# Second expert layer: W2 over the cross attention's buffers, three of its blocks loaded early, row factors reordered

**Profile.** How to read it: one execution, slowest core, us unless ns; L and a number is a source line. 1 busy time by engine, 2 the same in 40 slices (tenths; PEclk the granted TensorE clock), 3 DMA queues, 4 the chain that set the end, 5 groups by cost and what they waited for, 6 DMA issues and landing times. The chain is left out here.

```text
span 1050.1 us, 17011 instructions
## 1 busy us (share of the span) xinstructions
PE 842.2 (80%) x4784; PEld 683.3 (65%) x4784; DVE 651.2 (62%) x1845; ACT 398.7 (38%) x1078; POOL 376.2 (36%) x416
## 2 busy tenths in 40 slices
PE   0775777724889988999934999993399999999995
PEld 0544434413535556999933888882399999999995
DVE  5884888896658785876645788876333343343331
ACT  2432112104853324666613555431143434434331
POOL 7673000000112226766324453303443443444421
PEclk9996555556999988999975999996599999999998
DMA  7004122411262002565734665216511111111100
GB/s 232 15 22 103 38 55 53 61 26 35 92 272 118 1 1 78 180 185 167 150 107 134 224 221 201 61 41 246 176 30 34 42 37 37 42 36 38 40 18 21
DMA packets 61726, 96.38 MB, mean 92 GB/s; under 512 B 18671, under 2 KB 50096, under 8 KB 60426
## 3 DMA queue, kind: packets, MB, share of 16 engines
q1 hardware_dynamic: 37543, 61.60, 17.8%
q0 software_dynamic: 10688, 29.27, 10.1%
q10 hardware_dynamic: 13408, 4.47, 1.9%
HBM read 63.81 MB, written 28.66 MB: 88 GB/s over the span
## 5 line engine op out<-in xcount | busy, mean ns | idle before, releaser
L1982 PEld LDWEIGHTS f_bank<-f_xT,ctx_sb 128*128 128x128 f32 x1248 | 147.6, 194 | 4.0 <-issue 2.2
L1982 PE MATMUL f_bank<-f_xT,ctx_sb 128*128 128x128 f32 x1248 | 148.0, 278 | 1.6 <-ACT f_xT L1918 1.6
L1997 PE MATMUL f_bank<-f_w,ctx_sb 128*128 x624 | 141.0, 380 | 0.0
L1997 PEld LDWEIGHTS f_bank<-f_w,ctx_sb 128*128 128x128 f32 x624 | 115.8, 190 | 14.0
L2082 DVE TENSOR_TENSOR xres<-f_bank,f_b 128x256 f32<-128x256 f32 x39 | 16.6, 425 | 168.6 <-PE f_bank L1997 168.6
L1918 ACT ACTIVATE f_xT<-f_bank,f_lgb 128x128 f32<-128x128 f32 x78 | 31.5, 453 | 175.4 <-PE f_bank L1970 175.4
L1382 POOL DMA_INDIRECT rows<-ys,slot x64 | 65.3, 1020 | 88.0 <-DVE xres L1562 44.4
L1872 POOL DMA_INDIRECT out<-xres,f_row_out x39 | 39.2, 1004 | 156.2 <-DVE xres L2085 156.2
L1081 PEld LDWEIGHTS e_bank<-e_buf,e_xT 128*128 128x128 f32 x640 | 76.4, 196 | 1.0
L1081 PE MATMUL e_bank<-e_buf,e_xT 128*128 128x128 f32 x640 | 76.4, 279 | 0.0
L851 POOL DMA_INDIRECT rows<-xn,e_gidx x56 | 55.0, 983 | 26.1 <-issue 14.0
(11 more groups left out here) (358 smaller groups left out, 1797.0 us busy)
## 6 DMA issues: line engine op xcount, KB each, us to landing
ys<-e_arena SPq DMA_DIRECT2D x20, 512.0 KB, 3.6
l_w<-in_l_w SPq DMA_DIRECT2D x8, 1024.0 KB, 10.2
f_w<-in_l_w SPq DMA_DIRECT2D x4, 2048.0 KB, 15.9
xres<-in_x SPq DMA_DIRECT2D x4, 1024.0 KB, 9.5
e_w<-in_w SPq DMA_DIRECT2D x1, 4096.0 KB, 13.7
xr<-xres SPq DMA_DIRECT2D x8, 512.0 KB, 3.4
xn<-rows SPq DMA_DIRECT2D x6, 512.0 KB, 2.9
e_w<-in_w SPq DMA_DIRECT2D x1, 2048.0 KB, 17.5
```

What stands on the lines that cost most here:

```text
L1982: ins = pe.matmul(bank[4 * u + f // 4][:, (f % 4) * P:(f % 4 + 1) * P], w1_now[:, kb, f * P:(f + 1) * P], xT[u][:, kb, :], start=(kb == 0) ...
L1997: ins = pe.matmul(bank[4 * u + RES][:, 0:D], hT[u][:, f, :], flat2(flat2b(w2[:, f:f + 1, bass.ds(e, 1), :])), start=(f == 0), stop=(f == F ...
```

**Timings so far.**

| what | us |
|---|---|
| median of 3 runs (lowest to highest) | 1056.19 (1055.11 to 2193.43) |
| profiled execution, its own time | 1051.95 |
| its span | 1050.1 |
| TensorE matmul busy | 842.2 (80%) |
| VectorE busy | 651.2 (62%) |
| ScalarE busy | 398.7 (38%) |
| GpSimd busy | 376.2 (36%) |
| mean granted TensorE clock | 0.869 of full speed |

**Reference program.**

```python
def _L1_xattn_ref(hc, hq, w_sim, b_sim, W_qv, b_qv):      # 16 batches, hq has 77 rows
    Sim = (hc @ w1)[:, :, None] + (hq @ w2)[:, None, :] + einsum('bid,bjd->bij', hc * w3, hq) + b_sim[0]
    hq_hat = einsum('bij,bjd->bid', softmax(Sim, axis=2), hq)
    Batt = softmax(max(Sim, axis=2), axis=1)
    hc_hat = broadcast_to(einsum('bi,bid->bd', Batt, hc)[:, None, :], hc.shape)
    return concatenate([hc, hq_hat, hc * hq_hat, hc * hc_hat], -1) @ W_qv + b_qv

def _L1_ffn_ref(x, centroids, ln_g, ln_b, w1, b1, w2, b2):  # E = 8, D = 256, F = 1024
    aff = x @ centroids.T
    assign = argmax(aff, axis=1)
    order = argsort(assign); xs = x[order]; es = assign[order]
    alpha = sigmoid(take_along_axis(aff[order], es[:, None], axis=1))
    for e in range(8):
        h = relu(_layernorm(xs, ln_g[e], ln_b[e]) @ w1[e].T + b1[e])
        ye = xs + h @ w2[e].T + b2[e]
        y = y + where((es == e)[:, None], ye, 0.0)
    return (alpha * y + (1.0 - alpha) * xs)[argsort(order)]

x = x + _L1_xattn_ref(_layernorm(x), ctx, ...)
x = x + _L1_ffn_ref(_layernorm(x), ...)
```

**Patch.**

- W2's buffer is made before the cross attention, and the attention's larger buffers are cut from it. When the attention has used the first of them up, three of W2's eight blocks (3 MB) are loaded, ahead of the last two pairs' writes in the same queue. The other five blocks are issued first thing in the last layer.
- The broadcast of b2 is issued only when the table of factors has landed in DRAM.
- The helper that assigns slots drops a memset, a copy and a subtraction from its chain, and can run another operation in its middle. The last layer's first rstd reciprocal goes there.
- Two further reciprocals of the factors move ahead of the one-hot tables, and the last one (side) stands before the third table instead of behind it.

```diff
+W2_FIRST = 3
...
-def assign_slots(dve, chain, r, ohs, slots, ne, rank_ps, tot_ps, s_mask, s_rank):
+def assign_slots(dve, chain, r, ohs, slots, ne, rank_ps, tot_ps, s_mask, s_rank, aside=None):
...
+    chain(dve.memset(ex[:, 0:1], 0.0))
     dve.wait_ge(s_rank, 1)
     chain(dve.tensor_copy(totE.rearrange("p e t -> p t e"), tot_ps))
-    flat, cumf = totE.rearrange("p e t -> p (e t)"), cum.rearrange("p e t -> p (e t)")
-    chain(dve.tensor_tensor_scan(cumf, flat, flat, 0.0, ALU.add, ALU.max))
-    chain(dve.memset(sst[:, 0:1], 0.0))
-    chain(dve.tensor_copy(sst[:, 1:ne + 1], cum[:, :, NT - 1]))
-    chain(dve.tensor_tensor(cnt, sst[:, 1:ne + 1], sst[:, 0:ne], ALU.subtract))
+    flat, n = totE.rearrange("p e t -> p (e t)"), ne * NT
+    chain(dve.tensor_tensor_scan(ex[:, 1:n + 1], flat, flat, 0.0, ALU.add, ALU.max))
+    cum = ex[:, 0:n].rearrange("p (e t) -> p e t", e=ne)
+    first, end = cum[:, :, 0], ex[:, 1:n + 1].rearrange("p (e t) -> p e t", e=ne)[:, :, NT - 1]
+    chain(dve.tensor_tensor(cnt, end, first, ALU.subtract))
...
     chain(dve.tensor_tensor_scan(tend, tl, tl, 0.0, ALU.add, ALU.max))
+    if aside:
+        aside()
     chain(dve.tensor_tensor(delta, tend, tl, ALU.subtract))
-    chain(dve.scalar_tensor_tensor(delta, delta, float(P), sst[:, 0:ne], ALU.mult, ALU.subtract))
-    chain(dve.tensor_tensor(cumf, cumf, flat, ALU.subtract))
+    chain(dve.scalar_tensor_tensor(delta, delta, float(P), first, ALU.mult, ALU.subtract))
...
+        l1_w2 = sb(late, "l1_w2", [P, FB, E1, D])
...
+        mem, used = k["l1_w2"][:, :, :, :].rearrange("p f e d -> p (f e d)"), [0]
+        def carve(n):
+            used[0] += n
+            return mem[:, used[0] - n:used[0]]
+        qmod = carve(B * KD * C).rearrange("p (b k c) -> p b k c", b=B, k=KD)
+        brow = carve(B * C).rearrange("p (b c) -> p b c", b=B)
+        cval = carve(B * XW).rearrange("p (b n) -> p b n", b=B)
+        wqv = carve(3 * KD * XW).rearrange("p (j k n) -> p j k n", j=3, k=KD)
...
             for p in range(E1 // 2, NP):
+                if p == NP - 2:
+                    sp.wait_ge(q["sim"], B)
+                    sp.wait_ge(q["adr"], B)
+                    sp.wait_ge(q["out"], 9)
+                    sp.dma_start(k["l1_w2"][:, 0:W2_FIRST, :, :], a["l1_w2"][:, 0:W2_FIRST, :, :]).then_inc(k["s_w2"], 16)
                 rows_out(p)
...
         def _(sp):
+            for f in range(W2_FIRST, FB):
+                sp.dma_start(w2[:, f:f + 1, :, :], a["l1_w2"][:, f:f + 1, :, :]).then_inc(s_w2, 16)
             for dst, name in ((b1[:, :, :], "b1"), (lgb[:, :, :], "lgb")):
                 sp.dma_start(dst, a[name]).then_inc(w_in, 16)
+            sp.wait_ge(q["side_out"], 16)
             sp.dma_start(b2[:, :, :].rearrange("p e n -> p (e n)"), a["L1_ffn_b2"].rearrange("e n -> (e n)").partition_broadcast(P)).then_inc(w_in, 16)
-            for c in range(4):
-                sp.dma_start(w2[:, 2 * c:2 * c + 2, :, :], a["l1_w2"][:, 2 * c:2 * c + 2, :, :]).then_inc(s_w2, 16)
...
+            def first_spread():
+                dve.wait_ge(q["part"], REFINED)
+                dve.reciprocal(rstd[:, :], tt).then_inc(q["recip"], 1)
             assign_slots(dve, chain, r, (oh,), [slot[:, :]], NE,
...
-                         q["slot"], q["rank"])
-            dve.wait_ge(q["part"], REFINED)
-            dve.reciprocal(rstd[:, :], tt).then_inc(q["recip"], 1)
+                         q["slot"], q["rank"], first_spread)
+            dve.wait_ge(q["root2"], 1)
+            dve.reciprocal(tt, t0).then_inc(q["recip"], 1)
...
             dve.tensor_tensor(hi_hot, lohi[:, 1, :].unsqueeze(2).to_broadcast([P, NT, NTL1]),
                               cst[:, C_IOTA:C_IOTA + NTL1].unsqueeze(1).to_broadcast([P, NT, NTL1]), ALU.is_equal).then_inc(q["hot_e"], 1)
+            dve.wait_ge(q["part"], REFINED2)
+            dve.reciprocal(t0, tt).then_inc(q["recip"], 1)
...
-            dve.wait_ge(q["root2"], 1)
-            dve.reciprocal(tt, t0).then_inc(q["recip"], 1)
             low_bits(0)
             low_bits(1)
-            dve.wait_ge(q["part"], REFINED2)
-            dve.reciprocal(t0, tt).then_inc(q["recip"], 1)
-            low_bits(2)
             dve.wait_ge(q["part"], ALL_PARTS)
             dve.reciprocal(side[:, :, 4], alpha).then_inc(q["side"], 1)
+            low_bits(2)
             low_bits(3)
```

More of the change, by code:

```diff
@@ L98, in pick_first_max @@
     chain(dve.tensor_tensor(oh, rev.unsqueeze(1).to_broadcast([P, nt, ne]), wide(t1), ALU.is_equal))
-def assign_slots(dve, chain, r, ohs, slots, ne, rank_ps, tot_ps, s_mask, s_rank):
-    totE, cum, sst, cnt, ti, tl, tend, delta, red = (r[n] for n in (
-        "totE", "cum", "sst", "cnt", "ti", "tl", "tend", "delta", "red"))
-    t3 = r["t3"]
+def assign_slots(dve, chain, r, ohs, slots, ne, rank_ps, tot_ps, s_mask, s_rank, aside=None):
+    totE, ex, cnt, ti, tl, tend, delta, red, t3 = (r[n] for n in ("totE", "ex", "cnt", "ti", "tl", "tend", "delta", "red", "t3"))
     if len(ohs) == 2:
@@ L121, in assign_slots @@
     chain(dve.tensor_tensor_scan(tend, tl, tl, 0.0, ALU.add, ALU.max))
+    if aside:
+        aside()
     chain(dve.tensor_tensor(delta, tend, tl, ALU.subtract))
-    chain(dve.scalar_tensor_tensor(delta, delta, float(P), sst[:, 0:ne], ALU.mult, ALU.subtract))
-    chain(dve.tensor_tensor(cumf, cumf, flat, ALU.subtract))
+    chain(dve.scalar_tensor_tensor(delta, delta, float(P), first, ALU.mult, ALU.subtract))
     chain(dve.tensor_tensor(cum, cum, delta.unsqueeze(2).to_broadcast([P, ne, NT]), ALU.add))
     chain(dve.tensor_tensor(t3, rank_ps, cum.rearrange("p e t -> p t e"), ALU.add))
+    by_t = flat.rearrange("p (t e) -> p t e", e=ne)
     for oh, slot in zip(ohs, slots):
-        chain(dve.tensor_tensor(totE.rearrange("p e t -> p (e t)").rearrange("p (t e) -> p t e", e=ne), oh, t3, ALU.mult))
-        chain(dve.tensor_reduce(red, totE.rearrange("p e t -> p (e t)").rearrange("p (t e) -> p t e", e=ne), AX.X, ALU.add))
+        chain(dve.tensor_tensor(by_t, oh, t3, ALU.mult))
+        chain(dve.tensor_reduce(red, by_t, AX.X, ALU.add))
         chain(dve.tensor_copy(slot, red))
@@ L265, in build @@
         l1_w1 = sb(late, "l1_w1", [P, KD, E1, F1])
-        s_w1 = sem("s_w1")
+        l1_w2 = sb(late, "l1_w2", [P, FB, E1, D])
+        s_w1, s_w2 = sem("s_w1"), sem("s_w2")
         gscore = sb(late, "l1_gscore", [P, NT, 2 * E1])
@@ L747, in phase_moe0 @@
         r = {"totE": mask.rearrange("p t e -> p (t e)").rearrange("p (e t) -> p e t", e=NE), "t3": t3, "mask": mask,
-             "cum": scb.rearrange("p t e -> p (t e)").rearrange("p (e t) -> p e t", e=NE), "sst": sb(ctx, "e_sst", [P, NE + 1])[:, :],
+             "ex": ebuf[:, 0:NE * NT + 1],
              "ti": sb(ctx, "e_ti", [P, NE], I32)[:, :], "red": small[:, 2, 0:NT],
@@ L1309, in four @@
             return [[sb(ctx, f"a_{name}{g}{u}", shape) for u in range(2)] for g in range(2)]
-        sim, nmx, ssum, att = two("sim", [P, TPB, C]), two("nmx", [P, TPB]), two("ssum", [P, 2 * TPB]), two("att", [P, TPB, C])
+        sim = [carve(TPB * C).rearrange("p (i c) -> p i c", i=TPB) for u in range(2)]
+        nmx, ssum, att = two("nmx", [P, TPB]), two("ssum", [P, 2 * TPB]), two("att", [P, TPB, C])
         gmn, erow, esum, battn = two("gmn", [1, 1]), two("erow", [1, S]), two("esum", [1, 2]), two("battn", [P, TPB])
-        xn, hcT, prT, wp, attT = (four(n, s) for n, s in (("xn", [P, TPB, D]), ("hcT", [P, KD, S]), ("prT", [P, KD, S]),
-                                                          ("wp", [P, KD, XW]), ("attT", [P, S])))
+        wp, attT = (four(n, s) for n, s in (("wp", [P, KD, XW]), ("attT", [P, S])))
+        xn, hcT, prT = ([[carve(m * n).rearrange("p (m n) -> p m n", m=m) for u in range(2)] for g in range(2)]
+                        for m, n in ((TPB, D), (KD, S), (KD, S)))
         A, Ck = ([pb(ctx, f"a_{n}{u}", [P, 512]) for u in range(2)] for n in "AC")
@@ L1329, in phase_xattn @@
         gscore, mean3, std3, cwsum, rev1 = k["gscore"], k["mean3"], k["std3"], k["cwsum"], k["rev1"]
-        gate_mem = qmod[:, 0:2, :, :].rearrange("p b k c -> p (b k c)")
+        gate_mem = [qmod[:, 0:2, :, :].rearrange("p b k c -> p (b k c)"), ln[:, :, :].rearrange("p n t -> p (n t)")]
         G_END = 3 * KD * 2 * E1
@@ L1616, in gate @@
                 aff, oh = gscore[:, part, 0:E1], gscore[:, part, E1:2 * E1]
-                t3 = gate_mem[:, 0:n * E1].rearrange("p (t e) -> p t e", e=E1)
-                t1 = gate_mem[:, NT * E1:NT * E1 + n]
+                scratch = gate_mem[p0 > 0]
+                t3 = scratch[:, 0:n * E1].rearrange("p (t e) -> p t e", e=E1)
+                t1 = scratch[:, n * E1:n * E1 + n]
                 off, std = mean3[:, part], std3[:, part]
@@ L1736, in phase_moe1 @@
     with ExitStack() as ctx:
-        w2 = sb(ctx, "f_w2", [P, FB, NE, D])
+        w2, s_w2 = k["l1_w2"], k["s_w2"]
         b1 = sb(ctx, "f_b1", [P, NE, FB])
@@ L1757, in phase_moe1 @@
```

(8 more changed lines are left out.)

**Predicted.** It took TensorE to wait for data before the last layer's first W1 matmul: a 6.9 us shift there, plus at most a microsecond from shorter slots; 1056.2 less 7.4 gave 1048.8 us, 1043.5 to 1055 in 8 of 10.

**After the run.** The kernel now needs 0.63% less time.

The changed kernel takes 1048.39 us (median of 12 runs, 1045.05 to 1051.20), the kernel before 1055.27 us in the runs beside it. The ratio is 0.9937, 95% interval 0.9915 to 0.9959: 6.6 us faster (0.6%), with 4.3 to 9.0 us in the interval. The ratio leaves out one run of the kernel before, which took 2193.43 us.

The account below looks back on a forecast made before the run.

Parts of the forecast that it names:

- table issued 734.5 us: Last layer, factor table's write: issued at 734.5 us instead of 738.97, 4.5 us sooner.
- load over near 732: Last layer, W2's load: with 5.2 MB left from 719 us on, it ends near 732 instead of about 743.
- table landed 739.5: Last layer, factor table: lands at 739.5 us instead of 747.4, 7.9 us sooner.
- b2 landed 744.5: Last layer, b2's load: starts when the table has landed, takes 4.9 us and comes at 744.5 us.
- first matmul 746.5: Last layer, first W1 matmul on TensorE: starts near 746.5 us instead of 753.4, a gain of 6.9 us.
- The write alone: Factor table's write in the last layer: runs after W2's load has ended, in an estimated 5 us instead of 8.41.
- GpSimd's later steps: GpSimd's factor chain: later steps meet VectorE's one-hot work, each one perhaps stretched to over 1 us.
- the earlier issue of the table: Last layer, factors: earlier reciprocal starts GpSimd's chain 3.3 us sooner; the table is issued 4.5 us sooner.
- the free write: Factor table's write in the last layer: no longer under W2's load, 5 us instead of 8.41.
- the late b2: Behind the table: b2 lands at 744.5 us, and ScalarE then copies its half of the first weights before the first tile.
- The microsecond granted to shorter slots in the first expert layer: First expert layer: the shorter slots give at most a microsecond.
- The feared case: b2's broadcast crawls between fetches, landing after some 16 us instead of 4.9; ScalarE starts the first tile 4 us later: 1060 us.

**Why the prediction was right.**

**The main cause.** The factor table, 128 KB that every fetch of the last layer waits for, does not land before the bulk load of weights is over: in all four kernels where the two met it landed 3.8 to 4.4 us after the load's end. Before, that load (8.4 MB of W2 and 1 MB of b2) ran to 24.5 us after the layer's start, and the table landed at 28.28. With three blocks of W2 loaded during the cross attention and b2 held back, 5.2 MB are left, which end at 13.9 us; the table, issued sooner as well, is written alone and lands at 20.08. That is 8.2 us sooner at the table and, after 1.4 us given back behind it, 6.8 us sooner at the first matmul. From there on the two kernels are equal.

**The two halves do not add; the new order needs the early W2.** The table lands some 4.4 us (3.8 to 4.5) after the load's end or after its own issue, whichever is later. With all of W2 loaded late again, the table was issued just as early, but its write took 10.22 us and the first matmul started 5.4 us later. With the factors' order undone as well, the table was issued 3.7 us later and landed within 0.1 us of the same time. So the new order alone moved the first matmul by nothing (0.3 us the wrong way), while with W2 early it was worth 2.9 us. The early W2 was worth 2.1 us with the old order and 5.4 us with the new one. At the landing of the table, which comes before the wait for b2, the same gains are 0.1 and 3.65 us for the order, 2.2 and 5.7 us for the early W2. With both undone the first matmul still came 1.7 us sooner than in the kernel before: without b2 the load ended 3.0 us sooner and the table landed 2.4 us sooner, and 0.7 us was given back behind it.

**Point by point.** The prediction summed positions along the chain, and they came out: table issued 734.5 us (measured 734.68), load over near 732 (about 733), table landed 739.5 (739.16), b2 landed 744.5 (744.24), first matmul 746.5 (746.61). The write alone was put at 5 us and took 4.48; from b2's landing to the first matmul 2.0 us were allowed and 2.37 passed. GpSimd's later steps were expected to meet VectorE's one-hot work and did: four of them took 1.35, 1.27, 1.11 and 1.15 us. That the total, 1048.8 us, met the measured 1048.39 so closely is partly luck: the sum began at 1056.2 us, the median of three runs, where twelve gave 1055.27, and it took off 7.4 us where 6.6 to 6.9 were gained.

**What it had less well.** It took the earlier issue of the table ("4.5 us") and the free write (5 us instead of 8.41) as two terms of one sum and did not say that the first is worth nothing without the second; the sum held because both were made together. Of the 4.3 us by which the table was issued sooner, the order of the factors gave 3.67; the other 0.60 came from the shorter slots in this layer, since with the old order put back the table was still issued 19.27 us after the layer's start, against 19.87 before. It put the late b2 down to ScalarE's wait only; with b2 issued without the hold, the first fetch took 2.91 us to its first use instead of 4.64, so the broadcast also slowed the fetch. Against that, the same megabyte in the load stretched the table's write from 4.48 to 5.34 us. Net, the first matmul came 0.56 us sooner without the hold, which is too little to tell apart between two single traces: holding b2 back is not shown to gain or to lose. The microsecond granted to shorter slots in the first expert layer was there on the spot (VectorE's slot work took 9.18 us there instead of 10.34), but no gain reached the last layer's start, 719.08 us against 719.10; as that start lies anywhere from 717.8 to 722.4 us in six executions, one trace of each kernel can't say what became of it. The feared case, b2 crawling among the fetches for 16 us, did not come; it took 5.07.

**What stays open.** In whole times the early W2 shows (with all of W2 late and the new order the kernel took 0.9988 of the time before, the changed one 0.9937), but the new order does not. The kernel with the old order measured 0.9940 of the kernel before, the changed one 0.9937, in separate series with intervals of some 4.7 us; the 2.9 us between them are shown by the trace of one execution each, in which upstream drift is taken out by counting from the layer's start. Behind the table single traces differ too: b2, held back alike, took 4.31 to 5.07 us in four kernels. How the bulk load holds the table up inside the DMA engines was not measured. The Trainium skill, in "DMA: Bandwidth & Descriptors", section "Queues, rings and completion order", says that an engine serves its queues in turn, a whole packet from one before it switches; packets of 8 KB rows against packets of 32 B rows would give the small write little of the engine, and the write of 10.22 us beside the load, against 4.48 alone, agrees with that in direction, no more: no run here varied the rows of the small write.

**What to carry to other kernels.**

A small write or read that everything waits for should not run beside a bulk load: look for what the load's end sets, and move bulk bytes to an idle stretch earlier, or behind the small transfer. Before making a chain of work faster, check in the trace whether its result then waits for something else that has not moved; here 3.7 us of earlier issue bought nothing until the load was shortened too. Read such a gain off one stage of the trace, since whole times of the changed kernel alone spread by 6 us from run to run, and compare it in more than one execution when it is under a microsecond.

**What the runs showed of the hardware.**

A 128 KB write in rows of 32 bytes took 4.46 to 4.48 us with the bulk load over, and up to 10.22 us when it was issued into a load that moved 374 to 507 GB/s. It ended 3.8 to 4.4 us after the load in all four kernels where the two met, whether it had been issued 1.1, 2.2, 4.6 or 5.9 us before the load's end. Issued 5.9 us before the end, it still needed 4.3 us behind it, nearly the 4.48 us of a write alone. That it made almost no progress, rather than went at half speed, I had not expected.

The first indirect fetch took 2.83 and 2.91 us from its start to the first use of its rows in the two kernels where b2 had been loaded before, and 3.87 to 4.64 us in the four where the 1 MB broadcast of b2 ran beside it.
